# A graph layer's bias added by one bf16 product of three rows instead of one f32 product

### What does this kernel compute?

```
x = layernorm(x + x @ W)                        # W is scattered from the edge list
for l in range(4):                              # L = 4 layers, 4 relations r
    h   = einsum('ni,rio->rno', X, weights[l])
    agg = segment_sum(h[etype, src] * inv_deg, dst)
    out = agg + X @ roots[l] + biases[l]        # the bias of this document
    out = elu(layernorm(out) * gamma[l] + beta[l])
    X   = out + X
x = layernorm(x + X)
```

### Which lines change?

The bias row is no longer read in f32. Its three bf16 parts (the value rounded to bf16, what is left rounded again, and what is left then) are put in three partitions, and PE multiplies three rows of ones with them in one bf16 product. The parts are made on DVE by 15 small instructions of three partitions, once, between the splitting of the degrees and the first `selector`. The bias is now loaded into 3 partitions instead of 128, still in one DMA on SP's queue. PE waits once for the 15 steps before its first layer.

```diff
-        bias_b = sb("bias_b", [P, L, D])
+        bias_f = sb("bias_f", [3, L * D])
+        bias_h = bias_f[:].bitcast(BF16).rearrange("p (a l d) -> p a l d", a=2, d=D)[:, 0]
+        ones_h = bias_f[:, L * D // 2:L * D // 2 + P // 2].bitcast(BF16)
...
-            for a, b in ((biases, bias_b), (gammas, gamma_b), (betas, beta_b)):
+            sp.dma_start(bias_f[:], biases.rearrange("(o l) d -> o (l d)", o=1).to_broadcast([3, L * D])).then_inc(s["ld_par"], 16)
+            for a, b in ((gammas, gamma_b), (betas, beta_b)):
...
-                nc.tensor.matmul(accs[t % 2][:, 0:D], ones[0:1, :], bias_b[0:1, bass.ds(l, 1), :].rearrange("p a d -> p (a d)"),
+                nc.tensor.matmul(accs[t % 2][:, 0:D], ones_h, bias_h[:, bass.ds(l, 1), :].rearrange("p a d -> p (a d)"),
                                  start=False, stop=True, skip_group_check=True)
...
                 pe.wait_ge(s["cnt_max"], 1)
+                pe.wait_ge(s["bias_part"], 15)
...
             dve.wait_ge(s["ld_par"], 48)
+            dve.wait_ge(s["cnt_mm"], NG + 2)
+            bias_steps = [0]
+
+            def bias_step(ins):
+                bias_steps[0] += 1
+                ins.then_inc(s["bias_part"], 1)
+                dve.wait_ge(s["bias_part"], bias_steps[0])
+            b1, b2, b3 = (work[0:3, i, :].bitcast(BF16) for i in (0, 1, 2))
+            left = work[0:3, 3:5, :].rearrange("p a d -> p (a d)")
+            packed = bias_f[:].bitcast(BF16)
+            for h in range(2):
+                given, kept = bias_f[:, h * 2 * D:(h + 1) * 2 * D], packed[:, h * 2 * D:(h + 1) * 2 * D]
+                bias_step(v.tensor_copy(b1, given))
+                bias_step(v.tensor_tensor(left, given, b1, ALU.subtract))
+                bias_step(v.tensor_copy(b2, left))
+                bias_step(v.tensor_tensor(b3, left, b2, ALU.subtract))
+                bias_step(v.tensor_scalar(kept, b1, ident[0:3, 0:1], None, ALU.mult))
+                bias_step(v.scalar_tensor_tensor(out=kept, in0=b2, scalar=ident[0:3, 1:2], in1=kept, op0=ALU.mult, op1=ALU.add))
+                bias_step(v.scalar_tensor_tensor(out=kept, in0=b3, scalar=ident[0:3, 2:3], in1=kept, op0=ALU.mult, op1=ALU.add))
+            bias_step(v.memset(ones_h, 1.0))
             dve.wait_ge(s["made_quarter"], 1)
             dve.wait_ge(s["inv_rows"], 16 * J)
```

More of the change, by code:

```diff
@@ L199, in program @@
                    x_tr xT_ready x_mm x_stats x_mv x_newton
-                   typ_zero nat_off nat_hot hot_saved ld_typ hot_ready cnt_mm cnt_max inv_ready inv_left inv_split inv_saved inv_rows inv_zero made_quarter
+                   typ_zero nat_off nat_hot hot_saved ld_typ hot_ready cnt_mm cnt_max inv_ready inv_left inv_split inv_saved inv_rows inv_zero made_quarter bias_part
                    sel_ready t_sel inv_add ld_w2
```

### Where does the old version spend its time?

How to read it: one execution, slowest core, us unless ns; L and a number is a source line. 1 busy time by engine, 2 the same in 40 slices (tenths; PEclk the granted TensorE clock), 3 DMA queues, 4 the chain that set the end, 5 groups by cost and what they waited for, 6 DMA issues and landing times.

```text
span 2535.5 us, 40779 instructions
## 1 busy us (share of the span) xinstructions
PE 2014.7 (79%) x6490; PEld 1176.6 (46%) x6491; DVE 1362.6 (54%) x4785; ACT 221.8 (9%) x448; POOL 1550.7 (61%) x1632
## 2 busy tenths in 40 slices
PE   3477757777777778898889979888899698877775
PEld 2244434344444433445556633455566334455554
DVE  6675574445555542345566623345666324556677
ACT  2102200000011110000111100001111000000000
POOL 4200077777775207777777567777777377777772
PEclk8589959899999996678999965789999856777787
DMA  5002243344443223344444333344445333334341
GB/s 155 0 16 93 92 145 105 104 129 123 138 129 104 72 92 106 104 122 129 130 145 148 115 98 105 113 130 131 138 148 152 125 105 105 104 105 120 104 121 56
DMA packets 106090, 282.48 MB, mean 111 GB/s; under 512 B 30450, under 2 KB 41824, under 8 KB 105620
## 3 DMA queue, kind: packets, MB, share of 16 engines
q0 software_dynamic: 75264, 205.62, 28.4%
q10 hardware_dynamic: 19550, 62.97, 6.5%
q1 hardware_dynamic: 11110, 12.02, 1.6%
HBM read 221.13 MB, written 59.38 MB: 111 GB/s over the span
## 4 chain that ended last, share of the span: by engine, by line
PE 52%; issue 13%; POOL 10%; DVE 10%; DMA 8%; DVEq 2%; ACT 2%; POOLq 1%; ACTq 0%; SPq 0%
PE acc L555 26%; POOL ring L372 10%; PE hp L501 8%; DMA ring<-h_rows,idx 7%; PE pw L501 7%; PE acc L544 4%; PE acc L547 3%; PE rowb L564 1%; DVE S L1093 1%; DVE S L1042 1%; ACT XT L641 1%; POOLq L216 1%; PE tr L490 1%; PE acc L522 1%; DVE rsv L994 1%
## 5 line engine op out<-in xcount | busy, mean ns | idle before, releaser
L372 POOL DMA_INDIRECT ring<-h_rows,idx x1568 | 1503.9, 959 | 888.1 <-issue 819.8
L555 PE MATMUL acc<-ring,S 128*128 x3936 | 1242.6, 457 | 144.1 <-SPq L279 109.5
L555 PEld LDWEIGHTS acc<-ring,S 128*128 128x128 f32 x3936 | 781.3, 218 | 585.7 <-issue 499.0
L1106 DVE TENSOR_SCALAR S<-iota,ecol 128x128 f32<-128x128 f32 x1476 | 486.6, 367 | 665.6 <-PE acc L555 583.3
L1093 DVE SCALAR_TENSOR_TENSOR S<-iota,ecol,rowb 128x128 f32<-128x128 f32 x492 | 152.8, 346 | 201.2 <-PE acc L555 148.6
L501 PE MATMUL hp<-held,XT 128*128 128x512 f32 (+1 forms) x416 | 205.3, 639 | 29.4 <-ACT XT L641 29.4
L501 PE MATMUL pw<-held,XT 128*128 128x512 f32 (+1 forms) x384 | 192.1, 647 | 25.9 <-ACT XT L641 25.9
L544 PE MATMUL acc<-held,XT 128*128 128x256 f32 (+1 forms) x400 | 121.5, 432 | 57.9 <-issue 57.9
L723 ACT ACTIVATE work<-work 128x256 f32<-128x256 f32 x100 | 41.7, 417 | 1299.0 <-DVE work L1135 1293.4
L564 PE MATMUL rowb<-inv_sel,held 128*128 128x512 bf16 x123 | 48.5, 394 | 116.6 <-DVE S L1093 63.4
L1042 DVE TENSOR_TENSOR S<-iota,work 128x400 bf16<-128x400 f32 x196 | 108.6, 625 | 60.1 <-PE acc L522 60.1
(11 more groups left out here) (250 smaller groups left out, 918.3 us busy)
## 6 DMA issues: line engine op xcount, KB each, us to landing
h_rows<-hst ACTq DMA_DIRECT2D x100, 512.0 KB, 2.9
ring<-h_rows,idx POOLq DMA_INDIRECT x1568, 2.8
x_rows<-X ACTq DMA_DIRECT2D x1, 3200.0 KB, 10.0
held<-x_rows ACTq DMA_DIRECT2D x1, 3200.0 KB, 11.9
X<-x SPq DMA_DIRECT2D x1, 3072.0 KB
held<-weights SPq DMA_DIRECT2D x16, 128.0 KB, 4.0
held<-weights SPq DMA_DIRECT2D x4, 512.0 KB, 5.2
out<-X ACTq DMA_DIRECT2D x2, 1024.0 KB
```

The costliest lines, as they stand in the source:

```text
L372: pool.indirect_dma_start(ring[:, k, :], None, h_gather, bass.IndirectOffsetOnAxis(ap=idx[:, g * J + j:g * J + j + 1], axis=0)).then_inc(l ...
L555: nc.tensor.matmul(accs[t % 2][:, 0:D], S[:, at * J + j, :], ring[:, bass.ds((c + j) % SLOTS, 1), :].rearrange("p a d -> p (a d)"), start= ...
L1106: v.tensor_scalar(S[:, at * J + j, :], iota[:, t * P:(t + 1) * P], dst_c[:, bass.ds(c + j, 1)], inv_c[:, bass.ds(c + j, 1)], ALU.is_equal, ...
```

### How long did it take before?

| | us |
|---|---|
| median of 3 runs (lowest, highest) | 2535.83 (2535.79, 2540.32) |
| the profiled execution, its time | 2537.18 |
| the profiled execution, its span | 2535.5 |
| PE busy | 2014.7 (79%) |
| DVE busy | 1362.6 (54%) |
| POOL busy | 1550.7 (61%) |

### Faster or slower?

The edit saved 0.62% of the run time.

| | us |
|---|---|
| before, median of 5 runs (lowest, highest) | 2535.79 (2533.55, 2540.32) |
| after, median of 5 runs (lowest, highest) | 2522.37 (2520.43, 2524.93) |
| ratio, with its 95% interval | 0.9938 (0.9923 to 0.9953) |
| the profiled execution after: time, span | 2524.18, 2522.4 |

What follows compares the result with a forecast made beforehand. Gathers pace each layer until PE's last gather wait; behind it PE or DVE sets the end. Gains of 9.0, 4.9 and 3.5 less 1.0 make 16.4 us: 2520.8 profiled, 2519.5 as median, range 2513 to 2530.

Steps and rivals of the forecast that it cites:

- start of layer 0, to tile 3: Before layer 0's first selector: DVE's steps slow POOL's gathers, a loss of 1.0 us (0 to 3.0).
- layer 0, tile 3 to layer 1's first gather: Layer 0 behind its last gather wait: 22 tiles save 0.41 us each, 9.0 us (5.1 to 11.2).
- layers 1 and 2: Tiles 19 to 24 of both layers gain, earlier ones are hidden by gathers: 4.9 us (2.8 to 6.1).
- layer 3: Behind 2378.70, five biases on the chain, of tiles 14, 15, 16, 18 and 21: 3.5 us (1.5 to 4.5).
- One product, 0.62 to 0.21: Each bias product on PE, columns plus one unhidden weight load: 0.41 us saved at the upper level, 0.80 at the lower.
- The range's lower bound of 0.11: The bias product on PE costs its columns alone, 0.11 us at the upper level, a saving of 0.51.
- Which products count: Only 22 tiles of layer 0, tiles 19 to 24 of layers 1 and 2, and layer 3's end gain.
- the rival of the prediction: At layer 0's start DVE's steps block the gathers for all of 10.3 us: 2528.7 us, chance 0.08.
- Its own reading: Most of DVE's work runs beside undisturbed gathers all through layer 1; steps acting like that cost nothing.
- The rival of the clock: Lower clock level granted in layer 0: each 1% of busy time adds 2.9 us, a tenth gives 2548; chance 0.06.
- That only layer 0 gains: In the later layers' tails gathers or DVE take over at once: 2527.8 us, chance 0.12.
- The dear product: The bias product stays at 0.39 and 0.54 us, its load unhidden on either side: 2526.5 us, chance 0.10.

Runs made afterwards that it cites:

- run 6: The changed kernel once more, unchanged, for a further trace; 2518.21 us.
- run 5: Against the changed kernel: bf16 bias product in layer 0 alone, layers 1 to 3 with the one-row f32 product, 8 DVE steps; 2527.52 us, ratio 0.9955.
- run 4: The changed kernel with its 15 DVE steps moved ahead of the counting of the degrees, with other scratch space; 2519.69 us, ratio 0.9926.
- run 7: The changed kernel with 64 rows in the bf16 bias product instead of 3, the further bias rows zero; one execution, 2526.56 us.
- run 8: The changed kernel with 128 rows in the bias product and the DVE steps ahead of the counting of the degrees; 2516.81 us, ratio 0.9908.
- run 9: The changed kernel with each of the two three-operand DVE steps written as two steps; one execution, 2525.55 us.

### Why was the prediction right, point by point?

| us gained | predicted | first trace | second trace (run 6) |
|---|---|---|---|
| start of layer 0, to tile 3 | -1.0 | -1.5 | -1.5 |
| layer 0, tile 3 to layer 1's first gather | 9.0 | 7.8 | 10.5 |
| layers 1 and 2 | 4.9 | 3.4 | 7.1 |
| layer 3 | 3.5 | 3.4 | 3.0 |
| sum | 16.4 | 13.1 | 19.1 |

The rows are differences between starts in a trace and in that of before, at layers' first gathers, at tile 3 (514.12 before, 515.63 after) and at the end of the span. The medians of the runs lie 13.4 us apart, where 16.3 was said. Both traces are set against one trace of before, with its own dips: 1.7 us of the 10.5 are its 5.37 at 922.61, which the first trace shares.

- **One product, 0.62 to 0.21,** and at the lower level 1.15 to 0.35 (0.32 measured): right. The range's lower bound of 0.11, that the load may be hidden, is what 128 rows give.
- **Which products count.** Right in layers 0 to 2: in the second trace the 21 steps from tile 3 to tile 24 of layer 0 gain 8.4 us, 0.40 each. In that trace layer 1 gives nothing up to tile 16 and then gains again, from 9.04 there to 11.60 in tile 24; the prediction had let the gain begin at tile 19. New waits appeared where the prediction saw no room: at tile 15, and in the second trace also 0.60 us at 1374.67, tile 18.
- **The start.** The predicted 1.0 was the steps. The two held gathers cost 0.98, but 0.36 was lost there before too, when `selector` held one (its gather took 1.31 at 365.71), so the steps added 0.62 by the 31st gather. 0.59 more is the later start of the stage, 323.39 to 323.98, which varies more than that between executions; the other 0.3 up to tile 3 stays open. The steps took 8.8 us, not 10.3. `selector` was said to be 0.9 late and was 0.73 late, 0.60 of it from that start. The Trainium skill (SBUF — State Buffer, "SBUF: two separate sides") says that a DVE instruction in a two-port mode, or with two inputs in SBUF against a GpSimd operation that reads SBUF, shares ports with GpSimd, and that whoever takes them first keeps them for its whole instruction while the other waits. The trace agrees, by the 0.10, 0.13 and 0.50 worked out above. It does not make the rival of the prediction right, which had every gather stopped for all of the steps: four of the six gathers lost nothing. Its own reading, that most of DVE's work runs beside undisturbed gathers, was too wide: in the trace of before several lines of the later layers hold a gather too, as the last section tells.
- **Layers 1 and 2, the term that was furthest off.** In the first trace 1.5 us are missing: the dip behind two waits cost 2.1, and the last `node_products` of layer 1 had one as well (5.37 at 1452.39, where before and the second trace have 3.67). These two cost 3.8 together; without them the first trace would lie 2.3 above the 4.9. The second trace has 2.2 more than was said; 1.3 of them are a dip of before, whose last `node_products` of layer 2 took 6.71 where the second trace has 5.37, and most of the rest, 0.65, was gained in layer 1 ahead of tile 19 (8.98 at its first gather, 9.63 in tile 19), where the prediction counted nothing. The rival of the clock had a price for a lower level, but no term of the sum allowed for these dips, which come or stay away between two executions of the same kernel. What starts one at a given place is left open.
- **Layer 3, right in part by luck.** The sums of 3.4 and 3.0 are near the 3.5, but only about half of them came from the tiles that were named: 1.8 us of either were gained from the first gather to tile 14, where the prediction had none, and run 5, whose layer 3 has the old product, gains 2.0 there. Over the whole of layer 3 run 5 gains 1.6 on before without any change in it, and runs 4 and 7 no more than 1.2 with the change. So the traces vary there by as much as the term.
- **The rivals.** That only layer 0 gains is contradicted by layers 1 and 2, shorter by 2.6 to 9.7 us in all five traces with the change than in the two without. The dear product would have had 0.39 between starts; it had 0.21. A clock that falls in all of layer 0 was not seen: 0.98.
- **What was missed.** The prediction took 0.10 for the load behind the bias and left the root product ahead at 0.96. In fact a product of few rows costs 0.10 on both sides, and where a visit follows it 0.10 in that visit too. The start of the root product to the start of what follows the bias, and to the start of the record behind that, at the upper level:

| | to what follows | to the next, layer 0 (a `select` follows) | to the next, later layers (a visit follows) | ratio |
|---|---|---|---|---|
| before: f32, 1 row | 1.58 | 1.81 | 1.90 | 1 |
| run 3: f32, 128 rows | 1.29 | 1.51 | 1.51 | 0.995 |
| after: bf16, 3 rows | 1.17 | 1.40 | 1.49 | 0.9938 |
| run 2: bf16, 128 rows | 0.98 | 1.19 | 1.19 | 0.9907 |
| run 1: no bias | 0.86 | 1.08 | 1.08 | 0.9899 |

(Before: 0.96 ahead, with 0.62 to 0.63 behind.) Of the 0.72 us between before and no bias, f32 against bf16 is 0.31 to 0.32 (1.29 to 0.98, 0.43 to 0.11), the few rows 0.19 to 0.29, and the columns that are streamed in any case 0.12. In the later layers the few rows cost 0.10 more, 0.30 with bf16 and 0.39 with f32, and there the f32 product of 128 rows is nearly as cheap as the change's (1.51 and 1.49). The change took the first part and a piece of the second; run 2 takes nearly all of both and, with run 8, is the best version found.

### What carries over to other kernels?

A bias that is added by PE between products of 128 rows should have 128 rows too: here the rows of zeros cost less than a product of few rows, whose load, and a following visit's, weren't hidden. Price such an edit by starts, not by durations (the bias records' 0.28 says neither 0.21 nor 0.11), and look at the start of the instruction **behind** and of the one **ahead**. Before a term of 1 or 2 us is called wrong, take a second trace of the same kernel: here one differed from the other by 6 us. And set it against more than one trace of the kernel before: a single one has its own dips, and a term that looks right against it may be luck.

### What was unexpected of the hardware?

- A product of 1, 3 or 64 rows between products of 128 rows costs 0.10 us ahead and, for one bf16 record, 0.10 behind at the upper level, beyond its columns, and another 0.10 inside a visit that follows; with 128 rows none of these. The Trainium skill (TensorE: Matmul & The Clock Gate, "LDWEIGHTS (loading the stationary operand)") says that the number of rows doesn't change the length of a load; the rows agree to within 7 ns, 91 and 98. What it changes is whether the load is hidden: it began 0.22 us ahead of its product with 128 rows, and with its product with 3.
- An indirect gather that found DVE in the middle of certain steps took longer, as if it stopped 0.12 us after its own start until that step ended (0.10, 0.13, 0.36 and 0.50 us). It isn't a matter of bf16. In the trace of before, 38 gathers met a step of line 1132, 1136 or 1139, f32 with all tensors in SBUF, that had begun at least 0.23 us earlier and had 0.06 or more left: all were held, by what was left to within 0.01 us. 34 met one of `find`, line 1129 or line 1017 in the same way, which read PSUM: none was held. Nor did the reciprocal in f32 hold one, 0.95 us long, of which 0.14 was left (gather of run 9 at 357.30: 0.95).
- Steps that began less than 0.2 us ahead of that moment held none: at 358.80 + 0.12 = 358.92 DVE was 0.15 into a step of 0.75, and the gather took 0.95. There the step itself seems to have waited: the same step beside no gather's start took 0.68 in run 4. The limit is not sharp, since run 7 has a gather at 363.92 that was not held 0.22 into a step, and run 3 one at 364.68 that was held 0.20 into `selector`.
- The granted clock dips for a few us inside stretches that keep 0.94 to 0.99 on average (0.89 and 0.77 in the windows above): eight products take 5.37 instead of 3.67 us, in one execution and not in the next.
